# First layer: two of four heads transposed by VectorE and DMA, scores on half-height PE tiles, one weighing block, sums spread by DMA

### What does this kernel compute?

```python
# x: (1, 128, 256, 256) after a group norm; layer 0
x = (pair_rep - mu) * rsqrt(var + EPS) * ln_w + ln_b
q, k, v = proj(wq), proj(wk), proj(wv)          # (B, 4, 64, H, W)
g = sigmoid(proj(wg_w) + wg_b)
bias = einsum('hc,bcij->bhij', wb, x)
scores = einsum('bhcij,bhcik->bhijk', q, k) / sqrt(64) + bias[:, :, None, :, :]
a = softmax(scores, axis=-1)
o = g * einsum('bhijk,bhcik->bhcij', a, v)
y = x_in + einsum('oc,bcij->boij', wrep_w, o) + wrep_b
```

### What does the change do?

In the first layer, for heads 0 and 1 VectorE transposes the exponentials in blocks of 32 x 32 into `blocks`, one DMA per head stores them to DRAM and one loads them in transposed order; heads 2 and 3 stay with TensorE. The scores are taken from the unstacked parts: three matmuls of 64 rows per tile, those of two heads alternating on the two halves of the array, and the stacking DMAs are gone. All four heads are weighed in one block. The inverse sums are transposed by one small VectorE instruction, stored and loaded broadcast over 64 partitions; VectorE gates the weighed values from PSUM, and GpSimd multiplies by the spread sums. ScalarE instead of VectorE copies the values. The scores of heads 0 and 1 are taken a turn ahead, those of each head have a PSUM bank of their own, and the order on every engine follows. The diff, cut:

```diff
+        psS0 = [ps[:, b, :].rearrange("p (t k) -> p t k", t=JT) for b in range(4)]
+        psT0 = ps[:, 4, :].rearrange("p (t j) -> p t j", t=JT)
+        psJ0 = [ps[:, b, :].rearrange("p (t j) -> p t j", t=2) for b in (5, 6)]
...
+        rspread = prod_sb[:, 0, 0:MT * W].rearrange("p (m w) -> p m w", m=MT)
+        blocks = prod_sb[:, 1].rearrange("p (h x t j) -> p h x t j", h=2, t=JT, j=32)
+        turned_dram = nc.dram_tensor("turned_dram", [2, 2, P // 32, W, JT * 32], F32, kind="Internal").ap()
...
+            def store_sums(r, par):
+                sp.wait_ge(S0["turned"], r + 1)
+                wait(sp, r_loaded, r * (16 * HH0) - 16 * HH0)
+                sp.dma_start(sums_dram[par].rearrange("c (s j) -> s c j", j=SQ), rturned[:]).then_inc(r_stored, 16)
+
+            def spread_sums(r, par):
+                sp.wait_ge(r_stored, r * 16 + 16)
+                wait(sp, S0["og"], r)
+                for hh in range(HH0):
+                    sp.dma_start(rspread[hh * D0:(hh + 1) * D0],
+                                 sums_dram[par, 0:NH0 * JT].rearrange("(m g t) q -> g m (t q)", m=MT, g=HH0)[hh]
+                                 .partition_broadcast(D0)).then_inc(r_loaded, 16)
+
+            def store_blocks(r, h, par, half):
+                sp.wait_ge(S0["blk"], r * 2 + h + 1)
+                sp.sem_inc(sp_seen, 1)
+                wait(sp, b_loaded[par], half * 32)
+                sp.dma_start(turned_dram[par, h].rearrange("s (j x) c -> (s j) (x c)", j=32),
+                             blocks[:, h].rearrange("p x t j -> p (x t j)")).then_inc(b_stored[par], 16)
+
+            def load_turned(r, par, half):
+                sp.wait_ge(b_stored[par], half * 32 + 32)
+                sp.sem_inc(sp_seen, 1)
+                wait(sp, S0["av"], r - 1)
+                for h in range(2):
+                    sp.dma_start(pT_sb[:, par * NH0 + h].rearrange("p t (s c) -> p (t s) c", s=2),
+                                 turned_dram[par, h].rearrange("s (p u) c -> p s (u c)", u=JT)
+                                 ).then_inc(b_loaded[par], 16)
+
             def row0(b, k, prv, cur, nxt):
                 r = b * 4 + k
+                if cur:
+                    load_turned(r, k % 2, b * 2 + k // 2)
+                    store_sums(r, k % 2)
                 if cur and k % 2 == 0 and not (isinstance(b, int) and b * 2 + k // 2 + 2 >= NP):
...
+                if cur:
+                    spread_sums(r, k % 2)
+                if nxt:
+                    for h in range(2):
+                        store_blocks(r + 1, h, (k + 1) % 2, b * 2 + (k + 1) // 2 if cur else 0)
...
+            def normalise_outputs(r):
+                pool.wait_ge(S0["gate"], r + 1)
+                pool.wait_ge(r_loaded, r * (16 * HH0) + 16 * HH0)
+                wait(pool, S0["out"], r)
+                nc.gpsimd.tensor_tensor(og_sb[:], gr_sb[:], rspread, ALU.mult).then_inc(S0["og"], 1)
...
+            def pair0(i, par, first, out, sums, rest):
+                p = i * 2 + par
+                if first:
+                    center_pair(i, par)
+                if out:
+                    normalise_outputs(p * 2 - 4)
+                if first:
+                    split_pair(i, par)
+                if sums:
+                    sum_pair(i - 2 + (par + 1) // 2, (par + 1) % 2)
+                if out:
+                    normalise_outputs(p * 2 - 3)
+                if rest:
+                    residual_pair(i - 1 + par, 1 - par)
...
-            def scores0(r, h, par, nth):
-                g = r * NH0 + h
-                if h == 0:
-                    pe.wait_ge(l0_stacked[par], nth * (16 * 4 * HH0))
-                wait(pe, S0["exp"], g * 2 - 2)
-                m, hh = h // HH0, h % HH0
+            def scores0(r, m, par):
+
+                wait(pe, S0["exp"], (r * NH0 - NH0 + m * HH0 + HH0) * 2)
                 for t in range(JT):
-                    for a in range(2):
-                        last = mm(psS[h % 2][:, t, :], stacked0[:, par, hh, 0, m, t * P:(t + 1) * P],
-                                  stacked0[:, par, hh, 1 + a, m, :], start=(a == 0), stop=(a == 1))
-                last.then_inc(S0["s"], 1)
+                    for n, (a, c) in enumerate(PARTS):
+                        for hh in range(HH0):
+                            rows = slice(hh * D0, (hh + 1) * D0)
+                            last = mm(psS0[m * HH0 + hh][:, t, :], qk_sb[rows, par, a, m, t * P:(t + 1) * P],
+                                      qk_sb[rows, par, 2 + c, m, :], start=(n == 0), stop=(n == 2))
+                last.then_inc(S0["s"], HH0)
...
+            def turn_probs0(r, h):
+                pe.wait_ge(S0["exp"], (r * NH0 + h) * 2 + 2)
+
+                wait(pe, S0["pt"], r * 2 + h - 2)
+                for t in range(JT):
+                    for u in range(JT):
+                        last = nc.tensor.transpose(psT0[:, u, t * P:(t + 1) * P],
+                                                   p_sb[:, h, t, u * P:(u + 1) * P], ident_sb[:])
+                last.then_inc(S0["t"], 1)
+
+            def weigh_values0(r, par, half):
+
+                pe.wait_ge(S0["pt"], r * 2 + 2)
+                pe.wait_ge(b_loaded[par], half * 32 + 32)
+                pe.wait_ge(S0["ve"], r + 1)
+                wait(pe, S0["gate"], r)
+                for m in range(MT):
+                    for u in range(JT):
+                        for hh in range(HH0):
+                            h, lo = m * HH0 + hh, hh * D0
+                            o, pt = psO[lo:lo + D0, m, :], pT_sb[:, par * NH0 + h, u, :]
+                            if h < 2:
+                                o = o.rearrange("p (t s j) -> p s t j", t=JT, j=32)
+                                pt = pT_sb[:, par * NH0 + h].rearrange("p t (s u c) -> p (t s) u c", s=2, u=JT)[
+                                    :, :, u].rearrange("p s (t j) -> p s t j", t=JT)
+                            last = mm(o, v_sb[:, par, u, h * D0:(h + 1) * D0], pt,
+                                      start=(u == 0), stop=(u == JT - 1), skip_group_check=True)
+                last.then_inc(S0["av"], 1)
...
+                two_on = not (isinstance(r, int) and r + 2 >= H)
+                k2 = (k + 2) % 4
+                xr2 = [xparts[:, k2 // 2, a, (k2 % 2) * W:(k2 % 2 + 1) * W] for a in range(2)]
+                if nxt and not cur:
+                    pe.wait_ge(S0["ln"], 1)
+                    project(0, split0["q"], xr).then_inc(S0["q"], 1)
+                if nxt:
+                    wait(pe, S0["ve"], r + 1)
+                    wait(pe, S0["fin"], r - 1)
+                    project(1, split0["k"], xr).then_inc(S0["k"], 1)
+                if cur:
+                    scores0(r, 1, k % 2)
+                if prv:
+                    weigh_values0(r - 1, (k - 1) % 2, (b - (k == 0)) * 2 + (k - 1) % 4 // 2)
+                if cur:
+                    turn_probs0(r, 2)
+                if nxt:
+                    pe.wait_ge(S0["qe"], r + 2)
+                    project(0, split0["g"], xr).then_inc(S0["g"], 1)
+                    pe.wait_ge(S0["ke"], r + 2)
+                    scores0(r + 1, 0, (k + 1) % 2)
+                    for t in range(JT):
+                        for n, (a, c) in enumerate(PARTS):
+                            last = mm(psJ0[1][:, t, :], xr[a][:, t * P:(t + 1) * P], split0["v"][:, c, :],
+                                      start=(n == 0), stop=(n == 2))
+                    last.then_inc(S0["v"], 1)
+                if cur:
+                    turn_probs0(r, 3)
+                if nxt and two_on:
+                    if k2 % 2 == 0:
+                        pe.wait_ge(S0["ln"], (b + (k == 2)) * 2 + k2 // 2 + 1)
+                    pe.wait_ge(S0["ge"], r + 2)
+                    project(0, split0["q"], xr2).then_inc(S0["q"], 1)
+                if prv:
+                    if nxt:
+                        pe.wait_ge(S0["ve"], r + 2)
+                    else:
+                        pe.wait_ge(S0["fin"], r - 1)
+                    pe.wait_ge(S0["og"], r)
+                    for m in range(MT):
+                        last = mm(psJ0[1][:, 0, :], wrep_sb[:, m, :], og_sb[:, m, :],
+                                  start=(m == 0), stop=(m == MT - 1))
+                    last.then_inc(S0["out"], 1)
...
+            def exponentials0(r, h, par):
+                act.wait_ge(S0["max"], r * NH0 + h + 1)
+                if h < 2:
+                    wait(act, S0["blk"], r * 2 + h - 1)
+                else:
+                    wait(act, S0["t"], r * 2 + h - 3)
+                for t in range(JT):
+                    nc.scalar.activation(p_sb[:, h, t, :], psS0[h][:, t, :], ACT.Exp,
+                                         bias=nmax[:, par, 2 * h + t:2 * h + t + 1], scale=-1.0,
+                                         accum_out=rsum[:, par, 2 * h + t:2 * h + t + 1]).then_inc(S0["exp"], 1)
+
+            def copy_turned0(r, h, par):
```

(149 more changed lines are left out.)

41 lines of the change are left out of this document (14 added, 27 removed).

### Where does the old version spend its time?

The page is one execution under the profiler, slowest core; times in us unless marked ns, Lnnn a source line. Parts: engine busy times, 40 slices in busy tenths (PEclk is TensorE's granted clock), DMA queues, the critical chain, the costliest instruction groups (busy, mean ns, idle before and its releaser), DMA issues.

```text
span 4802.9 us, 136268 instructions
## 1 busy us (share of the span) xinstructions
PE 4579.5 (95%) x40196; PEld 3592.0 (75%) x40196; DVE 3959.4 (82%) x12015; ACT 3806.7 (79%) x11656; POOL 2185.5 (46%) x1950
## 2 busy tenths in 40 slices
PE   4549999999999999999999989999999999999999
PEld 0007777777777777777777767888888888888887
DVE  6767888888888888888888878888888888888888
ACT  3437888888888888888888868888888888888887
POOL 3005555555555555555555543333333333333333
PEclk7869999999999999999999999999999999999999
DMA  8974555555555555555545533444444444444443
GB/s 331 336 273 128 134 137 138 135 133 132 135 138 136 136 132 133 135 139 135 136 131 133 137 98 101 105 106 106 106 106 106 106 106 106 106 106 107 107 105 92
DMA packets 492432, 648.94 MB, mean 135 GB/s; under 512 B 82672, under 2 KB 319600, under 8 KB 492400
## 3 DMA queue, kind: packets, MB, share of 16 engines
q1 hardware_dynamic: 492400, 648.55, 48.9%
HBM read 242.42 MB, written 70.25 MB: 65 GB/s over the span
## 4 chain that ended last, share of the span: by engine, by line
PE 92%; DMA 3%; SPq 2%; DVE 1%; issue 1%; ACT 1%; POOL 0%; POOLq 0%; DVEq 0%; ACTq 0%
PE ps L560 18%; PE ps L576 16%; PE ps L599 11%; PE ps L655 10%; PE ps L539 10%; PE ps L550 5%; PE ps L637 5%; PE ps L585 4%; PE ps L631 3%; PE ps L703 3%; PE ps L691 3%; DMA abuf<-in_ln_b_dram 1%; DMA p_sb<-in_ln_b_dram 1%; PE ps L507 1%; PE ps L665 1%
## 5 line engine op out<-in xcount | busy, mean ns | idle before, releaser
L743 ACT ACTIVATE p_sb<-ps,nmax 128x256 f32<-128x256 f32 x4096 | 1922.9, 481 | 496.7 <-DVE nmax L912 483.7
L912 DVE CUSTOM_DVE_ANT_0 ps<-ps,nbias 128x256 f32<-128x256 f32 x4096 | 1654.7, 448 | 343.9 <-PE ps L550 224.6
L560 PE MATMUL ps<-ident_sb,p_sb 128*128 128x128 f32 x8192 | 1230.5, 273 | 0.4 <-ACT p_sb L743 0.4
L749 ACT ACTIVATE pT_sb<-ps 128x512 f32<-128x512 f32 x1664 | 1003.2, 603 | 123.0 <-PE ps L560 118.8
L560 PEld LDWEIGHTS ps<-ident_sb,p_sb 128*128 128x128 f32 x8192 | 960.1, 141 | 21.7 <-ACT p_sb L743 1.0
L743 ACT ACTIVATION_READ_ACCUMULATOR p_sb<-ps,nmax 128x1 f32 x4096 | 856.9, 209 | 0.0
L576 PE MATMUL ps<-pT_sb,v_sb 128*64 128x256 f32 (+1 forms) x8192 | 829.1, 388 | 0.0
L945 DVE SCALAR_TENSOR_TENSOR qk_sb<-ps,qk_sb 128x512 f16<-128x512 f32 x768 | 528.7, 688 | 200.4 <-ACT qk_sb L767 195.5
L539 PE MATMUL ps<-stacked 128*128 128x256 f16 x4096 | 618.0, 274 | 4.5 <-DMA stacked<-qk_sb 2.8
L422 POOL TENSOR_TENSOR sqr<-x 128x512 f32<-128x512 f32 x128 | 133.3, 1041 | 1004.9 <-DVE x L977 1004.9
L912 DVE DVE_READ_ACCUMULATOR2_ANT nmax<- 128x1 f32 x4096 | 577.3, 141 | 0.0
(11 more groups left out here) (129 smaller groups left out, 8048.5 us busy)
## 6 DMA issues: line engine op xcount, KB each, us to landing
stacked<-qk_sb SPq DMA_DIRECT2D x3072, 64.0 KB, 2.0
stacked<-qk_sb SPq DMA_DIRECT2D x1024, 128.0 KB, 2.3
x_in<-in_x_dram SPq DMA_DIRECT2D x128, 256.0 KB, 3.1
w_in<-in_ln_w_dram SPq DMA_DIRECT2D x128, 256.0 KB, 3.4
b_in<-in_ln_b_dram SPq DMA_DIRECT2D x128, 256.0 KB, 3.6
x_dram<-x SPq DMA_DIRECT2D x128, 256.0 KB, 2.2
ya<-x_dram SPq DMA_DIRECT2D x128, 256.0 KB, 2.7
out_dram<-sq SPq DMA_DIRECT2D x128, 256.0 KB, 2.2
```

The costliest lines, as they stand in the source:

```text
L560: last = nc.tensor.transpose(psT[h % 2][:, u, t * P:(t + 1) * P], p_sb[:, h % 4, t, u * P:(u + 1) * P], ident_sb[:])
L743: nc.scalar.activation(p_sb[:, h % 4, t, :], psS[h % 2][:, t, :], ACT.Exp, bias=nmax[:, par, 2 * h + t:2 * h + t + 1], scale=-1.0, accum_o ...
L749: nc.scalar.activation(pT_sb[:, h], psT[h % 2], ACT.Copy).then_inc(S["pt"], 1)
L912: last = v.tensor_tensor_reduce(psS[h % 2][:, t, :], psS[h % 2][:, t, :], nbias[:, h, t, :], 1.0, BIG, ALU.add, ALU.min, nmax[:, par, 2 * ...
```

### What were the times without the change?

| | before |
|---|---|
| time, median of three runs | 4812.96 us |
| profiled execution: time, span | 4804.68 us, 4802.9 us |
| TensorE matmul busy | 4579.5 us (95%) |
| VectorE busy | 3959.4 us (82%) |
| ScalarE busy | 3806.7 us (79%) |
| GpSimd busy | 2185.5 us (46%) |
| share of the chain that ended last | PE 92%, DMA 3%, SPq 2% |

### What happened to the run time?

The edit cost 1.2% of the run time.

The changed kernel took 4869.51 us (median of four runs, 4866.77 to 4872.74) against 4813.59 us before, now with a fourth run: a ratio of 1.0115, with a 95% interval of 1.0097 to 1.0132. It is slower by 56 us, 1.2%, where 374 us less were forecast. The first layer's rows alone, from the first key projection to the last output product of the two traces, went from 2499.8 us to 2553.6 us.

A forecast was written before the change was run, and what follows sets the result against it. TensorE was taken to bound the first layer: its row falls from 9.76 to 8.0 us, plus 0.3 us of waits gives 8.3 us. Over 256 rows that is 374 us less: 4435 us, range 4335 to 4600 us.

The forecast's parts named there:

- TensorE's own work falls to about 8.0 us per row: First layer, TensorE: from 9.76 us a row, less 0.88 and 0.44 us of transposes and 0.43 us of scores.
- The term was set at 1.29 us for the scores of a row: TensorE's scores: 24 half-height matmuls, run together, take the time of 12, 1.29 us instead of 1.72 us.
- 0.3 us of new waits: First layer's row: allowance for waits between five engines in fixed order, raising the row from 8.0 to 8.3 us.
- The terms for VectorE: VectorE's row: loses 0.98 us and twice 0.69 us, gains four transposes and 0.2 us for the sums; given as 7.2 us.
- the transposes of VectorE: Four new 128 x 256 transposes a row on VectorE, estimated at 0.45 us each from half the 0.69 us copy plus overhead.
- the DMAs: First layer's DMA round trips: claimed to have most of a row of slack.
- the way named for slower: VectorE held up in SBUF beside GpSimd: transposes 1 us each, rows 10.0 us, 4875 us in all; chance of slower 0.06.

### Why was the prediction wrong?

**The cause of the measured outcome.** The kernel became 56 us slower because the row of the first layer is no longer set by TensorE's work but by one chain of dependent steps across three engines, and that chain, 9.92 us per row, is longer than the 9.72 us that TensorE's work took before: 0.20 us in each of 256 rows, 51 of the 56 us. In one row of the changed kernel's trace the chain has six parts: from the key projection over the scores of heads 2 and 3 to their maxima 1.78 us; maxima and exponentials of head 2 2.06 us; its transposes, the gate projection and the next row's scores of heads 0 and 1 on TensorE 2.27 us; their maxima and the exponentials of head 0 on ScalarE, behind the copy of the values there, 2.14 us; head 0's block transposes on VectorE 1.10 us; the residual add, up to the next key projection, which needs the add's bank, 0.44 us. Cut at the starts of steps, these parts add up to the row of 9.79 us whatever they are. What makes them a chain is that at each cut the trace has an engine waiting for the part before, or still busy with it. The experiments bear it out. With half of head 1's transposes left out, which run beside TensorE's work, the kernel took 4864.4 us, no change: VectorE waited 0.5 us longer per row for the scores instead, and rows in which GpSimd delayed nothing took 9.78 to 10.06 us as before. With half of head 0's left out, which stand on the chain, such rows took 9.42 to 9.69 us; the kernel gained 29 us, the rest hidden by GpSimd's late input loads. With these loads issued earlier too it took 4768.7 us, against 4864.4 us with the earlier loads alone. The work taken away is equal, so the place in the chain counts, not the amount.

**Right: TensorE's own work falls to about 8.0 us per row.** By the starts of the groups it is 8.1 us: projections 2.8 us, scores 1.5, weighing 1.95, transposes 0.93, and 0.86 us for the output product, as in the kernel before. (Its busy time, which takes in the tails of groups that nothing follows, is 8.3 us.) Two half-height matmuls do run together: 12 of them take 0.76 us, where 6 of full height take 0.65 to 0.75 us. The Trainium skill, "TensorE: Matmul & The Clock Gate", Part 3: Packing small matmuls, says that matmuls on different row groups of the array overlap; the trace agrees, with 0.063 us per matmul against 0.11 us. The term was set at 1.29 us for the scores of a row and measured 1.52 us: half height saved 0.2 us where 0.43 us were forecast.

**Wrong, and the step that failed: 0.3 us of new waits.** The prediction of 4435 us, from rows of 8.3 us, added up each engine's work, found 7.2, 7.4 and 6.9 us beside TensorE's 8.0 us, and gave waits a lump of 0.3 us. The sums were fair: per row of 9.92 us VectorE is busy for 7.9 us, ScalarE for 7.3 us and GpSimd for 6.7 us. (The terms for VectorE, 7.97 - 0.98 - 0.69 - 0.69 + 1.80 + 0.20, give 7.6 us and not 7.2; that is still below 8.0 us and changed no conclusion.) But the waits are 1.8 us beside the 8.1 us of work, six times the allowance; TensorE stands idle for 66 us in 400, 1.6 us per row. That all engines fit into 8.0 us says nothing of a chain that takes from each in turn. The diff shows the chain: on VectorE the residual add stands behind head 0's transposes, and on TensorE the next scores stand behind head 2's transposes, which need exponentials that ScalarE has only just begun. In the kernel before, transposes trail the exponentials by two heads, so that TensorE always has other work, and it never idled.

**Undersized: the transposes of VectorE.** They were put at 0.45 us and measured 0.55 us. By the sum that is 0.4 us of VectorE's time and does not matter there; 0.2 us of it lies on the chain, in head 0's two.

**Half right: the DMAs.** The round trip of the turned blocks (2.8 us to store, 3.0 us to load, by the medians) does have slack; no wait of TensorE for it shows. But the load of the next inputs, for which GpSimd never waited before, came to stand in GpSimd's loop: it waits 5 us for it in every pair of rows. That loop is nearly as long as the chain; GpSimd's only other large wait, for VectorE's gated values, is 0.5 us per row. That cost the changed kernel nothing: with the load issued earlier and the wait down to 0.7 us per pair it took 4864.4 us. It did hide improvements: with half of head 0's transposes left out the gain was 29 us with the late load, and 96 us with the load issued earlier in SyncE's queue.

**Wrong as well: the way named for slower.** The prediction's rival was VectorE at 1 us per transpose, held up by GpSimd. They take 0.55 us, and GpSimd's product beside them 1.27 us. The Trainium skill, "SBUF — State Buffer", Who interferes with whom, says that a VectorE instruction with at most one SBUF input, outside the modes with two ports, does not contend with GpSimd; the trace agrees within 0.02 us, with transposes of 0.53 us while GpSimd idles and 0.55 us while it runs. The time came out on that side, 4869.5 us near the 4875 us named, but for another reason.

**A first reading of the trace that also failed.** TensorE's largest wait, 1.2 us per row, is for the residual add. Moving the add ahead of both transposes took away much of this wait and made the kernel slower, 4924.9 us: the add then waited for the output product, the transposes came later, and TensorE's wait for the exponentials of head 2 grew from 16.6 to 43.2 us in 400. A wait at one point of a closed chain cannot be taken off there if the same steps still follow one another.

What stays open: the reordering of TensorE that puts head 2's transposes behind the next scores, worth 22 us beside the late load, was not run with the early one; nor was ScalarE's copy of the values moved behind head 0's exponentials, which by the trace start about 0.2 us after head 0's maxima. It was not tried either what the strides of the blocks cost in the transposes' 0.55 us.

### What carries over to other kernels?

Before adding up engines, follow one item of the pipeline once round, from the buffer it takes to the step that frees that buffer, with latencies and with whatever stands ahead in each engine's queue: with one such buffer, this sum is a lower bound on the period just as each engine's work is. Work taken off the busiest engine pays only as far as the longest such loop allows, and work moved to an engine with room can make the loop longer. To tell a loop from a full engine, take the same amount of work away at two places of its queue. Where nothing comes back, look which wait grew: another path may be just as long. And when a gain falls short, look whether a second loop, such as a load exposed in a slower engine's queue, has taken over.

### What was not expected of the hardware?

A block transpose of 128 x 256 f32 on VectorE took 0.55 us by the starts, while the pass that adds the bias and takes the maximum of a tile of the same size took 0.38 us. The Trainium skill, "Vector Engine (DVE) Microarchitecture Reference", 3.8, says that the transpose is pipelined to sustain one element per cycle and lane; by the trace it is nevertheless the slower of the two, here with strided operands on both sides.
